# Four attention layers with decomposed position biases: a shorter projection ahead of the first head, sums copied by ScalarE, and one load moved from tile 10 to tile 5

**Trace summary.** How to read it: one execution, slowest core, us unless ns; L and a number is a source line. 1 busy time by engine, 2 the same in 40 slices (tenths; PEclk the granted TensorE clock), 3 DMA queues, 4 the chain that set the end, 5 groups by cost and what they waited for, 6 DMA issues and landing times.

```text
span 6955.1 us, 139199 instructions
## 1 busy us (share of the span) xinstructions
PE 6778.3 (97%) x53600; PEld 4259.6 (61%) x53600; DVE 5488.7 (79%) x10165; ACT 4705.9 (68%) x10033; POOL 932.6 (13%) x967
## 2 busy tenths in 40 slices
PE   6999999999999999999999999999999999999998
PEld 4666666666666666666665666656666566666664
DVE  6887888778887788877888778887788878877883
ACT  2777676667666677666776767667676676766775
POOL 2112010110102110121111111102101121101110
PEclk8999999999999999999999999999999999999999
DMA  5667676666767667676666666766667666666663
GB/s 141 143 147 159 135 151 144 157 155 136 152 133 161 148 140 155 141 164 139 148 142 147 156 144 142 154 144 157 143 141 155 137 162 141 141 149 143 147 146 90
DMA packets 306306, 1013.72 MB, mean 146 GB/s; under 512 B 107440, under 2 KB 196976, under 8 KB 215920
## 3 DMA queue, kind: packets, MB, share of 16 engines
q1 hardware_dynamic: 305648, 1004.81, 64.9%
HBM read 745.26 MB, written 255.69 MB: 144 GB/s over the span
## 4 chain that ended last, share of the span: by engine, by line
PE 92%; DMA 3%; DVE 2%; ACT 2%; issue 0%; POOL 0%; SPq 0%; POOLq 0%; DVEq 0%; ACTq 0%
PE work L791 28%; PE work L861 26%; PE work L782 25%; PE work L807 6%; DMA moving<-rel_scratch 3%; PE work L826 2%; PE work L845 2%; ACT probs L547 2%; PE work L834 1%; DVE mpart L660 1%; PE work L813 0%; DMA qk_scratch<-back 0%; DVE xb L651 0%; POOL back L495 0%; DVE stats L610 0%
## 5 line engine op out<-in xcount | busy, mean ns | idle before, releaser
L660 DVE TENSOR_REDUCE mpart<-work 128x1 f32<-128x512 f32 (+1 forms) x8640 | 5094.3, 631 | 1164.7 <-PE work L791 1101.2
L547 ACT ACTIVATE probs<-work 128x512 f32<-128x512 f32 (+1 forms) x8640 | 4086.2, 565 | 977.9 <-PE work L782 962.8
L791 PE MATMUL work<-mkeys,hi 128*128 128x512 f32 (+1 forms) x8640 | 3424.1, 398 | 28.9 <-ACT probs L547 13.9
L782 PE MATMUL work<-moving,keys 113*128 113x512 f32 (+1 forms) x8640 | 3309.2, 384 | 76.7 <-DMA moving<-rel_scratch 71.8
L791 PEld LDWEIGHTS work<-mkeys,hi 128*128 128x128 f32 x8640 | 1653.0, 191 | 668.3 <-DVE mpart L660 369.0
L861 PE MATMUL work<-probs,vall 128*17 128x288 f32 x27648 | 2019.0, 410 | 0.0
L782 PEld LDWEIGHTS work<-moving,keys 113*128 113x128 f32 x8640 | 1652.1, 191 | 414.3 <-DMA moving<-rel_scratch 75.0
L861 PEld LDWEIGHTS work<-probs,vall 128*17 128x17 f32 x27648 | 637.9, 97 | 861.3 <-ACT probs L547 361.1
L480 POOL TENSOR_TENSOR full<-full,hi 128x384 f32<-128x384 f32 x576 | 579.5, 1006 | 1382.5 <-DVE hi L705 1382.5
L807 PEld LDWEIGHTS work<-image,tab 128*48 128x48 f32 x6912 | 401.9, 124 | 544.3 <-ACT probs L547 478.6
L535 ACT ACTIVATE full<-work 48x384 f32<-48x384 f32 x576 | 278.5, 483 | 527.9 <-PE work L807 527.9
(11 more groups left out here) (42 smaller groups left out, 650.2 us busy)
## 6 DMA issues: line engine op xcount, KB each, us to landing
moving<-rel_scratch SPq DMA_DIRECT2D x1728, 144.0 KB
moving<-qk_scratch SPq DMA_DIRECT2D x288, 576.0 KB
rel_scratch<-hi SPq DMA_DIRECT2D x192, 432.0 KB, 5.9
rel_scratch<-full SPq DMA_DIRECT2D x192, 432.0 KB, 5.4
moving<-rel_scratch SPq DMA_DIRECT2D x288, 288.0 KB
image<-qk_scratch SPq DMA_DIRECT2D x384, 144.0 KB, 4.2
keys<-qk_scratch SPq DMA_DIRECT2D x192, 288.0 KB, 4.8
qk_scratch<-split_hi SPq DMA_DIRECT2D x144, 192.0 KB, 3.9
```

Of the source, the lines that this page charges most:

```text
L547: act.activation(probs[:, tile % RING, lo:up], bank[:, 0:up - lo], ACT.Exp).then_inc(act_read, 1)
L660: dve.tensor_reduce(mpart[:, u % 2, q, m:m + 1], bank[:, 0:MSPLIT[m][1] - MSPLIT[m][0]], AX.X, ALU.max)\
L782: pe.matmul(bank[:, 0:up - lo], tile_of(keys[0:K_ROWS, u % 2, :], c, third), moving[0:K_ROWS, slot_of(u, third)[0], lo:up], start=True, st ...
L791: pe.matmul(bank[:, 0:up - lo], hi[:, u % 2, q * P:(q + 1) * P], mkeys[:, u % 2, lo:up], start=True, stop=True).then_inc(for_dve, 1)
```

**Old kernel.**

- median of 3 runs: 6956.17 us
- profiled execution, its own time: 6956.88 us
- its span: 6955.1 us
- TensorE matmul busy: 6778.3 us (97%)
- VectorE busy: 5488.7 us (79%)
- ScalarE busy: 4705.9 us (68%)
- GpSimd busy: 932.6 us (13%)
- chain that ended last: PE 92%, DMA 3%, DVE 2%, ACT 2%
- mean granted clock of TensorE: 0.988

**Reference program.**

```python
def layer(x):                                        # four times
    g = groupnorm(x, 32 groups)
    q, k, v = split(g @ qkv_w + qkv_b)               # per head (2304, 16)
    attn = (q * 16**-0.5) @ k.T                      # (2304, 2304)
    attn += rel_h[:, :, :, None] + rel_w[:, :, None, :]   # q . Rh per row, q . Rw per column
    out = softmax(attn) @ v
    return x + out @ proj_w + proj_b
```

**Change tried.** Of stage 0, only the first third of q/k (heads 0 to 3) and v are projected in unit -3, in turns. The 12 other q/k groups stand in tiles 0 to 11 of unit -1. x and the weights are asked for before the constants; the large constants are prepared on VectorE after the first normalisation. `sums` is copied to `oraw` by ScalarE instead of VectorE, at the same tile. The load of the second third of the next unit is asked for at tile 5 instead of tile 10.

```diff
-    first = [("gn", 0, 0), ("gn", 0, 1)] + [("qk", 0, m, g) for m in range(3) for g in range(NB)] \
-        + [("v", 0, k) for k in range(QT // 2)]
+    first = [("gn", 0, 0), ("gn", 0, 1)] + [item for g in range(NB) for item in (("qk", 0, 0, g), ("v", 0, g))] \
+        + [("v", 0, k) for k in range(NB, QT // 2)]
+    for k in range(2 * NB):
+        plan[-1][k][3].append(("qk", 0, 1 + k // NB, k % NB))
...
-            def stage_stored(s):
+            def stage_stored(s, m=2):
                 for k in range(2):
-                    sp.wait_ge(qk_stored[k], 32 * 9 * (s + 1))
+                    sp.wait_ge(qk_stored[k], 32 * 3 * (3 * s + m + 1))
             def image_load(u):
-                if u % HEADS == 0:
-                    stage_stored(u // HEADS)
+                s, h = divmod(u, HEADS)
+                if h % 4 == 0:
+                    stage_stored(s, h // 4)
...
-            for dst, name in ((c_keys, "key_onehot"), (c_max, "max_onehot"), (c_tab, "rel"), (ident[:, :], "ident"),
-                              (gmat[:, :], "gmat"), (qkscale[:, :], "qkscale"), (hlmask[:, :], "hlmask")):
-                sp.dma_start(dst, a[name]).then_inc(const_in, 16)
             x_load(0, 0)
             x_load(0, 1)
             weights(0)
+            for dst, name in ((gmat[:, :], "gmat"), (qkscale[:, :], "qkscale"), (ident[:, :], "ident"),
+                              (hlmask[:, :], "hlmask")):
+                sp.dma_start(dst, a[name]).then_inc(small_in, 16)
+            for dst, name in ((c_tab, "rel"), (c_max, "max_onehot"), (c_keys, "key_onehot")):
+                sp.dma_start(dst, a[name]).then_inc(const_in, 16)
             proj_weights(0)
-            for m in range(3):
-                for g in range(NB):
-                    qk_store(0, m, g)
+            for g in range(NB):
+                qk_store(0, 0, g)
...
+                    if u == -1 and 0 < t <= 2 * NB:
+                        qk_store(0, 1 + (t - 1) // NB, (t - 1) % NB)
                     if j == 0 and t in (9, 10):
+                        sp.wait_ge(for_act, place["qk", s, 2, NB - 1] + 1)
...
-                    if t == 10 and 0 <= u + 1 < UNITS:
+                    if t == 5 and 0 <= u + 1 < UNITS:
                         slot_load(u + 1, 1)
...
+                if u == -1:
+                    for k in range(8):
+                        split(0, 1 + k // NB, k % NB)
...
                         low(u + 2, r)
+                        if u == -1 and r < 4:
+                            split(0, 2, r + 2)
...
+            def sums_out(u, part):
+                act.wait_ge(attended, TILES * (u + 1))
+                if u:
+                    act.wait_ge(o_ready, u)
+                act.activation(oraw[:, part, :], sums[:, part, 0:QCOL], ACT.Copy).then_inc(o_read, 1)
...
+                        if t == 1 and i < 2 and 1 <= u <= UNITS:
+                            sums_out(u - 1, i)
...
-            def sums_out(u):
-                dve.wait_ge(attended, TILES * (u + 1))
-                if u:
-                    dve.wait_ge(o_ready, u)
-                for part in range(2):
-                    dve.tensor_copy(oraw[:, part, :], sums[:, part, 0:QCOL]).then_inc(o_read, 1)
...
                                 normalise(0, 0)
                                 normalise(0, 1)
-                        if u >= 1 and (t, i) == (1, 0) and u <= UNITS:
-                            sums_out(u - 1)
+                                constants()
...
         def _(pe):
-            pe.wait_ge(const_in, 16 * 7)
-            pe.wait_ge(const_set, 6)
-            pe.wait_ge(pool_set, 3)
+            pe.wait_ge(small_in, 16 * 4)
...
+                    if u == 0 and r == 0:
+                        pe.wait_ge(const_set, 6)
+                        pe.wait_ge(pool_set, 3)
```

More of the change, by code:

```diff
@@ L180, in build @@
         sums, score, aux = work[:, 0:2, :], work[:, 2:2 + BANKS, :], work[:, 5:5 + BANKS, :]
+        small_in = sem("small_in")
         const_in = sem("const_in")
@@ L496, in split @@
                                    ALU.subtract).then_inc(qk_split, 1)
-            for m in range(3):
-                for g in range(NB):
-                    split(0, m, g)
+            for g in range(NB):
+                split(0, 0, g)
             for u in range(-2, UNITS):
+                if u == -1:
+                    for k in range(8):
+                        split(0, 1 + k // NB, k % NB)
                 s, j = divmod(u, HEADS) if u >= 0 else (-1, -1)
@@ L570, in consume @@
                                    scale=qkscale[:, 0:1]).then_inc(act_read, 1)
-            act.wait_ge(const_in, 16 * 7)
+            def sums_out(u, part):
[3 more added lines that the diff above has]
+                act.activation(oraw[:, part, :], sums[:, part, 0:QCOL], ACT.Copy).then_inc(o_read, 1)
+            act.wait_ge(small_in, 16 * 4)
             for u in range(-3, UNITS + 2):
@@ L590, in link, with constants @@
                 dve.wait_ge(gn_link, links[0])
[L592 to L602, removed]
+            def constants():
+                dve.wait_ge(const_in, 16 * 3)
+                dve.memset(sums[:, :, :], 0.0).then_inc(const_set, 1)
+                for b in range(2):
+                    dve.tensor_copy(keys[:, b, :], c_keys).then_inc(const_set, 1)
+                    dve.tensor_copy(mkeys[:, b, :], c_max).then_inc(const_set, 1)
+                link(dve.tensor_copy(tab[:, :, :, :], c_tab))
+                link(dve.tensor_tensor(c_tabl, c_tab, tab[:, :, :, :].bitcast(F32), ALU.subtract))
+                link(dve.tensor_scalar(c_tabl, c_tabl, hlmask[:, 1:2], None, ALU.mult))
+                dve.scalar_tensor_tensor(out=tab[:, :, :, :], in0=tab[:, :, :, :].bitcast(F32), scalar=hlmask[:, 0:1],
+                                         in1=c_tabl, op0=ALU.mult, op1=ALU.add).then_inc(const_set, 1)
+                dve.wait_ge(const_set, 6)
             def stat(s, k):
@@ L713, in _ @@
                 last = stat(0, k)
+            dve.wait_ge(small_in, 16 * 4)
             aggregate(0, last)
```

**Forecast.** The prediction took TensorE, 97% busy, to set the pace in the steady stage; 28 (start) + 40 (sums) + 80 (second third) = 148 us off 6956 gave 6808 us, range 6780 to 6855.

**After the run.** The kernel now needs 2.2% less time.

The kernel after took 6804.17 us (median of 4 runs, 6803.18 to 6813.57), against 6956.65 us before (median of 4 runs; three took 6955.40 to 6957.13 us, and one 11830.54 us, which the median leaves without weight); the ratio is 0.978, 95% interval 0.9769 to 0.9792. That is 152.5 us or 2.2% faster; the forecast was 6808 us.

A forecast was written before the change was run, and what follows sets the result against it.

The forecast's parts named there:

- 28 us at the start: Before the first head: x first and fewer q/k groups ahead of the first bias save 26 to 30 us net.
- 40 us from the copies of the sums: Second tile of every head: moving two copies to ScalarE saves 0.48 x 95 = 45 us, counted as 40.
- 80 us from the moved load: Second third asked for at tile 5: nearly all 71.8 us of TensorE's row waits return, plus some slow clock: 80 us.
- The feared case: Load at tile 5 meets other transfers in tiles 5 to 8; rows 2 us late in each of 96 heads: 7000 us.
- the size of the gain in a head: Second tile of every head: attention matmuls follow after 4.06 us with the copies on VectorE, 3.58 us without: 0.48 us.
- the reason given for the heads with q/k: Second tile of heads with q/k: the gain from the copies is somewhat less where ScalarE also evicts q/k.
- ScalarE's lead in score banks: Second tile of a head: about 1 us free per tile and three banks of lead let ScalarE copy without holding TensorE.
- The part given back in unit -1: Unit -1: the 12 other q/k groups cost 12 x 2 matmuls x 0.41 us = 10 us, VectorE and TensorE about level.

**Why the prediction came out right, and where its terms were off.**

The forecast was 28 us at the start, 40 us from the copies of the sums and 80 us from the moved load, 6808 us in all; measured were 6804.17 us. Two of the three terms were mis-sized, in opposite directions: the copies gave some 11 us less and the load some 18 us more. That the total came within 4 us is luck: the two errors nearly cancel.

**The main cause is the load of the second third at tile 5 instead of tile 10.** The forecast put TensorE's waits for row blocks of `moving`, 71.8 us in 16, down to a queue: in the heads that move x, its transfers and the 1 MB of the second third are asked for in the same two tiles. That was right. A row block of 144 KB behind them landed 12.47 us after it was asked for. The forecast gave it three tiles, 10.7 us, to land; it is asked for late in a tile, and TensorE stood idle for it after 8.1 us. With the load alone put back to tile 10 the kernel took 6907.09 us and the waits were back at 75.8 us in 16; and when, in the kernel before, only the transfers of x went to tiles 5 and 6, the waits fell to 6.6 us in 8 and the kernel took 6856.41 us instead of 6961.79 us. Either transfer taken out of tiles 9 and 10 removes nearly all of the stalls. The Trainium skill, "DMA: Bandwidth & Descriptors", section "Queues, rings and completion order", says that each DMA engine consumes the descriptors of a ring in ring order; the trace agrees: the second transfer of x had landed at 205.75 us, the second third at 212.67 us and the row block at 213.03 us, in the order asked for, and the DMA engines were busy at a share of 1.04 while the small row block waited its turn.

**The size of that term was too low: 80 us forecast, 97 us measured with the load alone put back.** The traces before and after agree: 103.1 us gained at the stalls, 5.3 us lost in other tiles. The forecast added only 8 us or so to the idle time for the slow clock. In the stall read in full, TensorE was idle for 4.42 us, but the tile took 6.75 us longer than without it, as the granted clock fell to 0.50 and stayed there for about 5 us afterwards: score matmuls came every 0.86 us instead of every 0.47 us. Over all stalls the idle time fell by 66.1 us, and the time by 103.1 us. Such a stall is worth about one and a half times its idle time.

**The forecast missed what the load would meet at tile 5, but it was little.** From tile 8 to tile 10 the kernel after took 5.3 us longer than the kernel before, in all heads together; in two kernels more with the load at tile 5, one with the copies back on VectorE and one with all q/k groups projected first, it was 10.5 us each. In the kernel after, four new waits for row blocks stand there, 1.6 us in all. Which transfers they queued behind, and what made the rest, was not shown. The feared case, 2 us in every head, needed some 35 times the 5.3 us.

**The copies of the sums gave 29 us in the traces, 31 us with the copies alone put back on VectorE, not 40.** The step that failed is the size of the gain in a head, and the reason given for the heads with q/k. Two things were missed. First, the attention matmuls of a new head must wait until the sums of the last are copied; ScalarE makes its second copy between two exps, it ends at 827.31 us and the matmuls start at 827.37 us, so 0.11 of the 0.48 us stay. That wait is on the copy itself, and ScalarE's lead in score banks, on which the forecast counted, does not shorten it. Second, in heads 4 to 6 the same tile holds a q/k group, and TensorE's own work filled it, with no idle time before any of its matmuls: 4.88 us with the copies on VectorE, 4.87 us without, so nothing was there to win in these 21 heads. It was not ScalarE's eviction of q/k that took the gain, as the forecast had it.

**The start gave 26.0 us, of 26 to 30 forecast**, though both of its parts were a little too large. The first bias came at 52.8 us, not near 50 us, as the last store of q/k landed at 47.4 us and the load of it, asked for from 47.5 us, at 52.7 us. The part given back in unit -1, the last one before the first head, was 7 to 8 us and not 10 us: a q/k group lengthened a tile there from 2.72 to 3.41 us, as TensorE had some slack behind VectorE. x asked for first was worth 10.2 us of the 26.0 (first projection at 25.6 instead of 35.8 us); the shorter projection was worth the rest, and undone alone it moved the first attention matmul by 15.8 us and the kernel by 16 us.

**What to carry to other kernels.**

A small transfer with a deadline waited here until the large ones asked for before it had landed, so count the bytes asked for in the tiles ahead of it, in the rarest kind of iteration too: here 16 of 96 heads made two thirds of the whole gain, and the averages (TensorE 97% busy) hid them. Moving either of the two colliding loads was nearly enough here. And count a stall of TensorE with the slow clock behind it, not by its idle time; but before counting a gain in every iteration, look at one iteration of each kind, as the engine that is relieved may not be what ended the tile.

**What the runs showed of the hardware.**

A stop of TensorE of 4.42 us was followed by about 5 us at a granted clock of 0.50, and cost 6.75 us. A transfer of 144 KB asked for behind two of 864 KB and 1008 KB more landed after 10.1 to 12.7 us in the 16 cases; in the case read in full all of them landed in the order asked for. Two copies of 128x288 float32 from the banks took 0.41 and 0.43 us on ScalarE, and 0.81 us together on VectorE, so moving them costs ScalarE about what it saves VectorE.
